# Graph attention and expert kernel: order of own shares, gathering and the activation's remainder on VectorE in the second layer

**Trace summary.** The page is one execution under the profiler, slowest core; times in us unless marked ns, Lnnn a source line. Parts: engine busy times, 40 slices in busy tenths (PEclk is TensorE's granted clock), DMA queues, the critical chain, the costliest instruction groups (busy, mean ns, idle before and its releaser), DMA issues.

```text
span 3085.8 us, 52042 instructions
## 1 busy us (share of the span) xinstructions
PE 2737.2 (89%) x18167; PEld 2578.4 (84%) x18169; DVE 2158.4 (70%) x5389; ACT 1111.7 (36%) x2041; POOL 1447.7 (47%) x1427
## 2 busy tenths in 40 slices
PE   8999999599999999999999578999999994219998
PEld 8999999499999999999999467888888884117776
DVE  6887786577666666666666368888888885886662
ACT  2222222233333333333333135555555553002333
POOL 6760123573344434344312376666666521006776
PEclk9999999799999999999999789999999997559999
DMA  3343554344445444444443246666666664007787
GB/s 115 124 131 127 132 153 135 106 135 114 131 133 134 127 126 132 117 139 116 133 129 112 78 131 186 213 212 208 208 210 212 212 206 166 0 4 129 139 143 134
DMA packets 244399, 431.43 MB, mean 140 GB/s; under 512 B 100134, under 2 KB 120630, under 8 KB 244128
## 3 DMA queue, kind: packets, MB, share of 16 engines
q1 hardware_dynamic: 163728, 292.70, 30.0%
q0 software_dynamic: 80400, 135.28, 19.4%
HBM read 305.86 MB, written 161.42 MB: 151 GB/s over the span
## 4 chain that ended last, share of the span: by engine, by line
PE 59%; DVE 17%; DVEq 8%; issue 6%; POOL 5%; DMA 2%; ACT 2%; ACTq 1%; SPq 1%; POOLq 0%
PE ps L1325 10%; PE ps L1327 10%; PE ps L1326 10%; PE ps L1289 3%; PE ps L1291 3%; PE ps L1290 3%; PE ps L1352 3%; DVE gathered L1946 2%; DVEq L1927 2%; DVEq L1943 2%; POOL att_pair L873 2%; PE ps L1365 2%; PE ps L1366 1%; PE ps L1367 1%; DVE ln_sum L1988 1%
## 5 line engine op out<-in xcount | busy, mean ns | idle before, releaser
L1325 PE MATMUL ps<-w_hi,act_hi 128*128 128x344 f32 x1896 | 619.9, 327 | 0.0
L1327 PE MATMUL ps<-w_hi,act_lo 128*128 128x344 f32 x1896 | 605.7, 319 | 0.0
L1326 PE MATMUL ps<-w_lo,act_hi 128*128 128x344 f32 x1896 | 605.3, 319 | 0.0
L873 POOL DMA_INDIRECT near_h<-h_rows,src_ok x158 | 162.2, 1026 | 643.1 <-DVEq L1927 613.4
L873 POOL DMA_INDIRECT att_pair<-att_rows,src_ok x316 | 307.2, 972 | 159.9 <-issue 95.4
L1103 ACT ACTIVATE act_hi<-ps 128x1024 fp32r<-128x1024 f32 x158 | 161.1, 1019 | 609.4 <-PE ps L1352 609.3
L1339 PE MATMUL ps<-fc_hi,act_hi 128*128 128x256 f32 (+1 forms) x1264 | 364.7, 289 | 0.0
L1341 PE MATMUL ps<-fc_hi,act_lo 128*128 128x256 f32 (+1 forms) x1264 | 363.4, 288 | 0.0
L1340 PE MATMUL ps<-fc_lo,act_hi 128*128 128x256 f32 (+1 forms) x1264 | 363.4, 288 | 0.0
L1325 PEld LDWEIGHTS ps<-w_hi,act_hi 128*128 128x128 f32 x1896 | 357.3, 188 | 1.5
L1327 PEld LDWEIGHTS ps<-w_hi,act_lo 128*128 128x128 f32 x1896 | 356.6, 188 | 0.0
(11 more groups left out here) (393 smaller groups left out, 6072.6 us busy)
## 6 DMA issues: line engine op xcount, KB each, us to landing
own<-h_rows SPq DMA_DIRECT2D x158, 512.0 KB, 4.4
h_rows<-h_out SPq DMA_DIRECT2D x79, 512.0 KB, 2.9
h_rows<-result SPq DMA_DIRECT2D x79, 512.0 KB, 5.2
x_in<-in_x_dram SPq DMA_DIRECT2D x78, 256.0 KB, 3.4
x_plus<-in_x_dram SPq DMA_DIRECT2D x78, 256.0 KB, 3.8
hot_rows<-hots_of SPq DMA_DIRECT2D x79, 192.0 KB, 1.9
hots_of<-hot_rows SPq DMA_DIRECT2D x79, 192.0 KB, 3.6
out_dram<-result SPq DMA_DIRECT2D x40, 256.0 KB
```

The costliest lines, as they stand in the source:

```text
L873: pool.indirect_dma_start(out=to, out_offset=None, in_=rows_of, in_offset=bass.IndirectOffsetOnAxis(ap=index, axis=0), bounds_check=end, o ...
L1325: pe.matmul(cols, act_hi[:, g % 2, a], w2_hi[:, k, w], start=(k == 0), stop=False)
L1326: pe.matmul(cols, act_hi[:, g % 2, a], w2_lo[:, k, w], start=False, stop=False)
L1327: mm = pe.matmul(cols, act_lo[:, g % 2, a], w2_hi[:, k, w], start=False, stop=(k == KH - 1))
```

**Starting point.**

| | before |
|---|---|
| median of three runs | 3089.15 us (3087.67 to 3095.48) |
| the profiled execution | 3087.49 us, its span 3085.8 us |
| TensorE matmul busy | 2737.2 us (89%) |
| VectorE busy | 2158.4 us (70%) |
| ScalarE busy | 1111.7 us (36%) |
| GpSimd busy | 1447.7 us (47%) |

**Computes.**

```python
def gat_conv(x, src, dst, W, att_src, att_dst, bias):   # 10000 nodes, 20000 edges, 4 heads of 256
    h = (x @ W).reshape(N, HEADS, HID)
    ...
    alpha = e / (s[dst] + 1e-16)                        # softmax over the edges of a node
    msg = alpha[:, :, None] * h[src]
    out = jax.ops.segment_sum(msg, dst, num_segments=N)
    return out.reshape(N, HEADS * HID) + bias

h = jax.nn.relu(gat_conv(layernorm(x), src, dst, W1, ...))
h = jax.nn.relu(gat_conv(h, src, dst, W2, ...))         # the second layer
x = x + h @ fcW + fcb
x = x + ffn(layernorm(x))                               # router with 8 experts
```

**Change tried.** In the second layer VectorE calls `own_shares` and `gather` of tile i+2 ahead of `low` of tile i+1; before, `low` came first. Nothing else is changed. In the first layer (`n == 0`) the order stays.

```diff
                 for i in range(-6 - n, NT + 4):
                     copy_out(i - 1, 2)
                     residual(i - 1, 1)
+                    own_shares(i + 1 + n)
+                    gather(i + 1 + n)
                     if n == 1:
                         low(i + 1)
-                    own_shares(i + 1 + n)
-                    gather(i + 1 + n)
                     spread_of(i - 1)
```

**Effect.** About level: a run takes 0.37% less time than it did.

| | before | after |
|---|---|---|
| median of six runs each | 3088.68 us (3087.67 to 3095.48) | 3077.12 us (3075.33 to 3079.52) |
| ratio, 95% interval | | 0.9963 (0.9953 to 0.9974) |
| span of the profiled execution | 3085.8 us | 3075.3 us |
| TensorE matmul busy in the second layer | 717.61 us | 714.09 us |
| VectorE busy in the second layer | 614.82 us | 620.04 us |

What follows compares the result with a forecast made beforehand. TensorE was taken to pace the second layer, losing some 50 us to VectorE. Nearly all of 31.4 us plus a few of the sums' 25.7 us go, about 10 us return: 25 us less, 3064 us, range 3045 to 3081.

Steps and rivals of the forecast that it cites:

- TensorE sets the pace, and what it loses it loses to VectorE: Second layer: TensorE paces; its waits for VectorE, some 50 us in about 720 us, are the most the change returns.
- Nearly all of the second product's wait for the own shares, 31.4 us, goes: TensorE's 28 waits of the second product for own_share, 31.4 us in all, nearly vanish as own shares move ahead.
- Behind a late rectified half, gathering fills the wait: Where act_hi comes late, own shares and gathering fill VectorE's 1.06 us wait whole; low messages come about 1 us sooner.
- Behind a prompt one VectorE falls 0.9 us back, which mostly fits: Where VectorE's act_hi wait is 0.21 us, gathering awaits the last sum; about 0.9 us lost, mostly absorbed by early messages.
- A few us of the sums' 25.7 us go, and about 10 us come back as waits for messages: TensorE's 25.7 us wait of the sums for low messages shrinks a few us; about 10 us return as message waits.
- The steps with a batch stage keep about half of the idle time: Steps carrying a batch stage exceed TensorE's tile, about 8.7 us, through VectorE's own work; they keep about half the idle time.
- The strongest way to the other side: VectorE and TensorE take turns, 0.9 us in half of the tiles: Gathering delays the remainder until sums end; 0.9 us in half of 79 tiles gives about 3100 us; slower had chance 0.05.

**Why the forecast direction was right and its size too large.**

**Main cause.** VectorE works its list in order and stood for 73.8 us of the second layer before the remainder, until ScalarE had written the rectified half. Gathering needs nothing from ScalarE and now fills that wait (6.0 us are left). That is the gain, and it is made in the odd steps, at whose `act_hi` ScalarE comes late because it has just normalised two tiles: 65.8 of the 73.8 us lie there, and with each normalisation cut from 0.80 to 0.39 us and the old order kept they fell to 36.9. With the new order in the odd steps alone the kernel took 3063.0 us, 23.7 us less than before. In the even steps the rectified half comes soon, and gathering instead waits for TensorE's sums, which the remainder used to cover: with the new order in those alone it took 3100.9 us, 12.6 us more than before. The change does both, and 11.6 us are left. A smaller part of both halves, some 7 of the 23.7 us and 3 to 4 of the 12.6 us by an estimate from the time at the lower granted clock (27.3 us before, 13.7 and 34.1 us in the two kernels), came with TensorE's clock; whether the order causes it is open.

Point by point:

- *TensorE sets the pace, and what it loses it loses to VectorE.* Right as far as it goes, but not a measure of what the change gives back. These waits existed, but cutting one without shortening VectorE's round gives next to nothing: with the own shares alone moved, TensorE's wait for them fell from 31.4 to 1.0 us, the wait ahead of the own sums rose from 3.0 to 34.1 us, and the kernel took 3085.2 us beside 3086.7. The Trainium skill, in "Perfetto Trace Analysis", section "Identifying the Most-Contended Engine", says to optimise the engine of highest occupancy first, and to judge TensorE by its share of peak arithmetic or by the busy share of its weight loads; by weight loads that is TensorE here, 669.30 us of the layer's 782.5 before the change against VectorE's 614.82. The Trainium skill, in "Perfetto Trace Analysis", section "Optimization Strategy", goes on to look for what ends the gaps of that engine and to let it come sooner. The run with the own shares alone did so for one gap, and the gap moved on to the next semaphore of the same engine.
- *Nearly all of the second product's wait for the own shares, 31.4 us, goes.* Right: 1.6 us are left. As an estimate of time saved it was the wrong term to add, for the reason above.
- *Behind a late rectified half, gathering fills the wait.* Right. In an odd step a wait of 2.09 us became one of 0.47 us, and the new order in the odd steps alone gave 23.7 us. That this is near the 25 us forecast is chance: the forecast added up other terms, TensorE's waits, and in that kernel TensorE's time without a matmul fell by 9.4 us only.
- *Behind a prompt one VectorE falls 0.9 us back, which mostly fits.* This is the step that failed. It was read from one step, with the messages ready early there, and priced at nothing for all even steps. It cost 12.6 us, about 0.3 us for each of some 40 even steps, and unevenly: with the new order in the even steps alone, two of every four of them grew by about 1.0 and 0.6 us (7.21 to 8.18 and 7.55 to 8.18), so there most of the 0.9 us came through. The way it takes is not a later high half of the messages (`msg_hi`) from ScalarE: in that kernel VectorE's wait for it stayed at 15.7 us in 2 places (16.1 us in 2 before). It rose where the odd steps have the new order, to 27.0 us in 19 places with those alone and to 33.2 us in 27 with both. With the even steps alone changed VectorE still stands 66.4 us before the remainder, in the odd steps, and now 21.5 us before gathering in the even ones.
- *A few us of the sums' 25.7 us go, and about 10 us come back as waits for messages.* Too small and at the wrong place: TensorE's waits that grew took 20.8 us, 15.7 us of them ahead of the own sums for the residual (3.0 to 18.7) and 5.1 us at the messages (25.7 to 30.8). With the change and the residual moved ahead of the statistics, the kernel took 3069.3 us beside 3088.3 before, so 7 to 8 us of that can be had.
- *The steps with a batch stage keep about half of the idle time.* They keep far more. Over 64 steps in a row TensorE stood 34.5 us in the three longest steps of each eight before and 30.0 us after, most of the 37.8 and 31.8 us that it stood in all 64. These are the starts of the statistics over two such steps, in the kernel after:

```profile
2176.11 0.69 DVE L1988 BATCH_NORM_STATS2 ln_sum<-result 128x6 f32<-128x512 f32 x1
...
2188.34 0.69 DVE L1988 BATCH_NORM_STATS2 ln_sum<-result 128x6 f32<-128x512 f32 x1
...
2197.72 0.69 DVE L1988 BATCH_NORM_STATS2 ln_sum<-bias_row 128x6 f32<-128x512 f32 x1
```

  12.2 and 9.4 us; a full step of TensorE without any wait took 8.53 us at the least. No run took a stage out, so what they cost altogether stays unmeasured.
- *The strongest way to the other side: VectorE and TensorE take turns, 0.9 us in half of the tiles.* This was the mechanism of the loss, at about a third of that price over all even steps.

VectorE's three waits (for the rectified half, the sums and the messages) against the time:

| kernel | the three waits, us | against before | time against before, us |
|---|---|---|---|
| before | 73.8 + 0 + 16.1 = 89.9 | | |
| own shares alone moved | 69.1 + 0 + 15.3 = 84.4 | -5.5 | -1.6 |
| the change | 6.0 + 33.6 + 33.2 = 72.8 | -17.1 | -11.6 |
| residual first as well | 6.0 + 31.9 + 32.8 = 70.7 | -19.2 | -19.0 |
| new order, odd steps | 20.9 + 16.2 + 27.0 = 64.1 | -25.8 | -23.7 |
| new order, even steps | 66.4 + 21.5 + 15.7 = 103.6 | +13.7 | +12.6 |
| old order, short normalisation | 51.2 + 0 + 16.4 = 67.6 | -22.3 | -23.3 |
| new order, short normalisation | 1.4 + 35.1 + 18.4 = 54.9 | -35.0 | -31.7 |

All seven differences have the right sign and lie within 6 us, but the columns of waits are no cause by themselves. VectorE does the same work in all these kernels (busy 614.6 to 620.0 us in the layer), so its waits must grow and shrink with the layer's length, whichever engine sets it. TensorE sets it in part of the steps: with the new order in the odd steps alone 25 of 64 steps in a row took it some 8.5 us each, without any wait. What shows the cause are the two kernels with the new order in one half of the steps.

**What to carry to other kernels.**

When two pieces of work on an in-order engine wait for different engines, put first the one whose input is there first, and look at this step by step: where steps alternate, the best order can alternate too, and one order for all gave half of what was there. Before counting another engine's wait as saved time, find the next semaphore at which it would stand; a wait of 31.4 us was removed for 1.6 us. Do not price a small delay at nothing because one step had room for it; in two steps of eight most of it came through. Add up the waits of the engine whose order is changed, new ones included.

**What was not expected of the hardware.**

The same matmuls behind nearly the same waits took longer in some batches than in others. Here are a slow and a quick stretch of the kernel after (window, us, PE, PEld, DVE, ACT, POOL, PEclk, DMA, GB/s), and the starts of the two products of a tile in each:

```profile
2188.00:2198.00 10.00, 8.14 (x49) 7.19 (x48) 8.63 (x27) 5.15 (x10) 6.67 (x7) 0.83 0.50 140
2345.00:2354.00 9.00, 7.16 (x53) 6.47 (x52) 7.99 (x26) 4.46 (x9) 6.12 (x6) 1.00 0.50 136
```

```profile
2194.22 0.41 PE L1336 MATMUL ps<-fcb_rows,one_rows 128*128 128x256 f32 x1
2197.85 0.28 PE L1336 MATMUL ps<-fcb_rows,one_rows 128*128 128x264 f32 x1
...
2350.09 0.28 PE L1336 MATMUL ps<-fcb_rows,one_rows 128*128 128x256 f32 x1
2353.04 0.28 PE L1336 MATMUL ps<-fcb_rows,one_rows 128*128 128x264 f32 x1
```

In the first the granted clock was 0.83 on average, a short piece of it at the lower level of 1.2 GHz, and a product took 3.63 us; in the second it was 1.00 (2.4 GHz) and the product took 2.95 us. TensorE had waited about 1.5 us ahead of the own sums in both. The kernel before shows such drops too (0.97 over its layer, as in the kernel after), so they explain little of the difference between the two: 27.3 us at the lower level between 1900 and 2560 us against 20.5 us are, as an estimate at half speed, 3.4 us at most. They weigh more in the kernel with the new order in the odd steps, with 13.7 us at the lower level.
